# Softmax of the next attention step worked inside this step's block loop, with two buffers of probabilities

**Profiler page.** One profiled execution on the slowest core, in us unless ns is written; L12 is line 12 of the kernel. 1 busy time (PEld: TensorE's weight loads), 2 busy tenths in 40 slices (PEclk: granted clock), 3 DMA queues, 4 the chain that ended last, 5 costly groups with the idle time before them and its releaser, 6 DMA issues.

```text
span 1105.8 us, 16928 instructions
## 1 busy us (share of the span) xinstructions
PE 1043.2 (94%) x5272; PEld 836.7 (76%) x5272; DVE 834.2 (75%) x1640; ACT 626.4 (57%) x1175; POOL 562.9 (51%) x440
## 2 busy tenths in 40 slices
PE   6899999999989999999999999999999999999887
PEld 5667887878868787878877788787887878787675
DVE  6988768787767877787776876778777887768765
ACT  3444666556645566456654566555665556655554
POOL 2856644485354754467354664448535574446100
PEclk9999999999999999999999999999999999999999
DMA  6010100011000110001100011000110010000000
GB/s 201 29 29 20 49 29 1 1 30 39 29 3 1 58 36 4 2 20 39 39 1 3 20 49 29 1 1 27 42 29 1 1 58 20 1 11 20 9 21 19
DMA packets 33679, 28.22 MB, mean 26 GB/s; under 512 B 1840, under 2 KB 26928, under 8 KB 33584
## 3 DMA queue, kind: packets, MB, share of 16 engines
q1 hardware_dynamic: 32336, 25.43, 7.4%
q10 hardware_dynamic: 1248, 1.62, 0.4%
HBM read 24.95 MB, written 2.10 MB: 24 GB/s over the span
## 4 chain that ended last, share of the span: by engine, by line
PE 74%; DVE 15%; issue 6%; ACT 3%; DMA 0%; DVEq 0%; ACTq 0%
PE turn L1149 11%; PE ctx L1178 6%; PE proj L1009 6%; PE proj L1011 6%; PE proj L1010 6%; PE ctx L1182 6%; PE ctx L1180 6%; PE score L1037 5%; PE score L1039 5%; PE score L1038 5%; DVE probs L718 4%; PE ctx L981 4%; PE ctx L982 4%; PE ctx L983 4%; DVE neg_max L703 2%
## 5 line engine op out<-in xcount | busy, mean ns | idle before, releaser
L681 DVE TENSOR_TENSOR pT_lo<-turn,pT_hi 128x512 fp32r<-128x512 f32 x288 | 195.7, 689 | 119.8 <-ACT pT_hi L633 116.7
L551 ACT ACTIVATE probs<-score,neg_max 128x128 f32<-128x128 f32 (+7 forms) x256 | 189.6, 741 | 142.6 <-DVE neg_max L703 137.6
L633 ACT ACTIVATE pT_hi<-turn 128x512 fp32r<-128x512 f32 x288 | 168.0, 596 | 146.9 <-PE turn L1149 144.8
L1149 PE MATMUL turn<-ident,probs 128*128 128x128 f32 x1152 | 173.2, 278 | 30.3 <-DVE probs L718 16.4
L703 DVE TENSOR_REDUCE neg_max<-score 128x1 f32<-128x128 f32 (+7 forms) x256 | 194.0, 758 | 8.8
L440 POOL TENSOR_TENSOR rot<-rot,sin_sb 128x512 f32<-128x512 f32 x75 | 103.0, 1373 | 191.6 <-ACT rot L535 191.6
L1149 PEld LDWEIGHTS turn<-ident,probs 128*128 128x128 f32 x1152 | 130.7, 140 | 90.9 <-DVE pT_lo L681 34.5
L1009 PE MATMUL proj<-xT_hi,w_hi 128*128 128x512 f32 x372 | 153.6, 413 | 8.0 <-DVE straight L691 5.7
L437 POOL TENSOR_TENSOR straight<-straight,cos_sb 128x512 f32<-128x512 f32 x30 | 41.6, 1388 | 213.0 <-ACT rot L544 213.0
L1011 PE MATMUL proj<-xT_hi,w_lo 128*128 128x512 f32 x372 | 146.3, 393 | 0.0
L1010 PE MATMUL proj<-xT_lo,w_hi 128*128 128x512 f32 x372 | 146.2, 393 | 0.0
(11 more groups left out here) (96 smaller groups left out, 1900.7 us busy)
## 6 DMA issues: line engine op xcount, KB each, us to landing
wo_stage<-wo SPq DMA_DIRECT2D x32, 256.0 KB, 3.2
w_stage<-wq SPq DMA_DIRECT2D x32, 256.0 KB, 2.8
acc<-x SPq DMA_DIRECT2D x4, 512.0 KB, 6.2
w_stage<-wk SPq DMA_DIRECT2D x8, 256.0 KB, 3.0
w_stage<-wv SPq DMA_DIRECT2D x8, 256.0 KB, 3.4
out<-acc SPq DMA_DIRECT2D x8, 256.0 KB, 2.0
cos_sb<-cos_t ACTq DMA_DIRECT2D x1, 512.0 KB, 6.7
sin_sb<-sin_t ACTq DMA_DIRECT2D x1, 512.0 KB, 7.6
```

Of the source, the lines that this page charges most:

```text
L551: act.activation(probs[:, h, 0:w], score_ps[h % 2][:, b:b + w], ACT.Exp, bias=neg_max[:, h:h + 1], accum_out=row_sum[:, h:h + 1]).then_inc ...
L681: return dve.tensor_tensor(out_lo, src_ps, hi.bitcast(F32), ALU.subtract)
L1149: last = pe.transpose(turn_ps[(PRE_TURNS + u) % 2][:, h * P:(h + 1) * P], probs[:, h, t * P:(t + 1) * P], ident[:])
```

**Starting point.**

- time, median of 3 runs (lowest, highest): 1106.81 us (1106.61, 1108.78)
- span of the profiled execution: 1105.8 us
- TensorE (PE) busy over the span: 1043.2 us, 94%
- VectorE (DVE) busy: 834.2 us, 75%
- ScalarE (ACT) busy: 626.4 us, 57%
- GpSimd (POOL) busy: 562.9 us, 51%
- TensorE busy between 127 and 258 us: 127.16 of 131.00 us
- VectorE, ScalarE busy in the same stretch: 100.00, 77.07 us
- TensorE busy between 1044 and 1106 us: 49.97 of 62.00 us

**Task.**

```
xn = layernorm(x)                                   # 1024 x 512
q, k, v = xn@Wq + bq, xn@Wk + bk, xn@Wv + bv        # rope on q and k
for each group g (8) and head r in it (4):
    scores = q[g, r] @ k[g].T / sqrt(128)           # causal mask
    probs  = softmax(scores)
    ctx    = probs @ v[g]
out = x + ctx_all @ Wo + bo + ffn(xn)
```

**Patch.** There are two tensors of probabilities, used in turn by even and odd steps. The scores of step s+1 are issued at places between the blocks of step s (SCORE_AT, by number of blocks n), and so are its maxima, exponentials, reciprocals and normalisations (MAX_AT, EXP_AT, INV_AT, NORM_AT); a place from 0 to n-1 is a block, the next ones lie after the blocks. ScalarE normalises heads 0 and 1 in every step and VectorE heads 2 and 3. The gaps' projections come one step earlier. To make room, the two pairs of staging buffers for weights become one pair, and wo_hi and wo_lo have six slots where they had eight. Cut to its core:

```diff
-SPLIT_UNITS = {2: (0, 1), 3: (2, 3), 4: (4, 5)}
-SPLIT_WO = {4: 0, 5: 1, 6: 2, 7: 3}
+ACT_HEADS = 2
+SPLIT_UNITS = {1: (0, 1), 2: (2, 3), 3: (4, 5)}
+SPLIT_WO = {0: ((0, 2), (0, 3)), 4: ((1, 0),), 5: ((1, 1),)}
+SCORE_AT = {1: (0, 0, 2, 2), 2: (0, 0, 1, 3), 3: (0, 0, 1, 3), 4: (0, 0, 3, 4), 5: (0, 0, 3, 6), 6: (0, 0, 2, 4), 7: (0, 0, 3, 5), 8: (0, 1, 4, 9)}
+MAX_AT = {1: (0, 0, 1, 1), 2: (0, 0, 2, 2), 3: (0, 0, 3, 3), 4: (1, 2, 3, 4), 5: (0, 2, 4, 5), 6: (1, 1, 3, 5), 7: (0, 2, 4, 6), 8: (3, 3, 5, 9)}
+INV_AT = {1: (2, 2, 2, 3), 2: (1, 2, 2, 4), 3: (0, 1, 4, 4), 4: (2, 3, 4, 4), 5: (3, 4, 5, 5), 6: (2, 5, 7, 7), 7: (3, 4, 8, 8), 8: (4, 4, 8, 9)}
+EXP_AT = {1: (1, 1, 1, 1), 2: (1, 1, 3, 3), 3: (1, 1, 4, 4), 4: (2, 3, 4, 6), 5: (3, 4, 6, 6), 6: (2, 3, 5, 6), 7: (2, 4, 6, 7), 8: (4, 4, 6, 9)}
+NORM_AT = {1: (1, 1, 1, 1), 2: (2, 3, 3, 3), 3: (3, 4, 4, 4), 4: (3, 4, 6, 6), 5: (4, 5, 6, 6), 6: (4, 7, 8, 8), 7: (5, 6, 7, 7), 8: (7, 7, 8, 10)}
+FILL_C_AT = {1: 0, 2: 1, 3: 1, 4: 2, 5: 0, 6: 2, 7: 2, 8: 0}
...
-        probs = sb("probs", [P, R, S])
+        probs_even = sb("probs_even", [P, R, S - P])
+        probs_odd = sb("probs_odd", [P, R, S])
...
 # TensorE, one step
-                    pe.wait_ge(probs_done, early_index(it, ls + 1))
-                    early = [h for h in range(R) if h not in late_heads(ls)]
-                    for t in range(min(i + 1, 2)):
-                        turn(t, early)
-                    pe.wait_ge(late_probs_done, late_index(it, ls + 1))
-                    for t in range(min(i + 1, 2)):
-                        turn(t, late_heads(ls))
-                    fill(it, ls, "C", final)
+                    for t in range(min(n, 2)):
+                        turn(t)
                     v = v_turn(ls, final)
-                    for t in range(i + 1):
+                    for t in range(n):
+                        if t == FILL_C_AT[n]:
+                            fill(it, ls + 1, "C", final)
+                        scores_at(t)
...
-                        if t == i and not last_step:
-                            score(it, ls + 1, 0)
                         if t + 2 <= i:
                             turn(t + 2)
...
+                    scores_at(n)
                     if not last_step:
-                        score(it, ls + 1, 1)
-                        fill(it, ls + 1, "A", final)
-                        score(it, ls + 1, 2)
+                        fill(it, ls + 2, "A", final)
+                    scores_at(n + 1)
                     pe.wait_ge(ctx_lo_done, it * STEPS + ls + 1)
...
-                    output(gl, range(ahead))
+                    output(gl, range(R)).then_inc(out_projected, 1)
+                    scores_at(n + 2)
                     if not last_step:
-                        score(it, ls + 1, 3)
-                        if i % 2 == 1:
-                            fill(it, ls + 1, "B", final)
-                    output(gl, range(ahead, R)).then_inc(out_projected, 1)
-                    if i % 2 == 0:
-                        fill(it, ls + 1, "B", final)
+                        fill(it, ls + 2, "B", final)
+                    scores_at(n + 3)
...
 # VectorE, one step
+                    def softmax_at(place):
+                        for h in range(R):
+                            if MAX_AT[n][h] == place and not last_step:
+                                row_max(it, ls + 1, h)
+                        for h in range(R):
+                            if INV_AT[n][h] == place and not last_step:
+                                invert(it, ls + 1, h)
...
-                        if not in_final:
-                            next_weights(it, ls, t)
-                        if job and t == min(i, C_TAKE + 2) and job[2] != V_UNIT:
-                            times_cos(it, *job)
+                        next_weights(it, ls, t, in_final)
+                        if c_job and t == COS_C_AT[n] and c_job[2] != V_UNIT:
+                            times_cos(it, *c_job)
+                        softmax_at(t)
...
-                        score_part(it, ls + 1, final)
+                    softmax_at(n)
+                    if not last_step:
+                        a_job = ended_job(ls + 2, "A", final)
+                        if a_job and a_job[2] != V_UNIT:
+                            times_cos(it, *a_job)
+                    softmax_at(n + 1)
                     add_output(it, ls)
+                    softmax_at(n + 2)
```

More of the change, by code:

```diff
@@ L56 @@
 V_TURN_STEPS = (1, 5)
-CTX_EARLY = 6
-SWAP_FROM = 0
-C_TAKE = 1
 ROWS_BLOCK = 2
-ACT_NORM = 4
-SPLIT_UNITS = {2: (0, 1), 3: (2, 3), 4: (4, 5)}
-SPLIT_WO = {4: 0, 5: 1, 6: 2, 7: 3}
+ACT_HEADS = 2
+SPLIT_UNITS = {1: (0, 1), 2: (2, 3), 3: (4, 5)}
+SPLIT_WO = {0: ((0, 2), (0, 3)), 4: ((1, 0),), 5: ((1, 1),)}
+STAGED_LOADS = UNITS + R
+SCORE_AT = {1: (0, 0, 2, 2), 2: (0, 0, 1, 3), 3: (0, 0, 1, 3), 4: (0, 0, 3, 4), 5: (0, 0, 3, 6), 6: (0, 0, 2, 4), 7: (0, 0, 3, 5), 8: (0, 1, 4, 9)}
[4 more added lines that the diff above has]
+FILL_C_AT = {1: 0, 2: 1, 3: 1, 4: 2, 5: 0, 6: 2, 7: 2, 8: 0}
+TAKE_C_AT = {1: (0, 0), 2: (0, 1), 3: (2, 2), 4: (2, 2), 5: (0, 2), 6: (5, 5), 7: (3, 4), 8: (2, 4)}
+SWAP_AT = {1: (0, 0), 2: (0, 1), 3: (2, 2), 4: (1, 1), 5: (2, 3), 6: (1, 4), 7: (2, 4), 8: (1, 2)}
+COS_C_AT = {1: 0, 2: 0, 3: 2, 4: 2, 5: 4, 6: 2, 7: 4, 8: 2}
 def gap_job(ls, gap, final=False):
@@ L150, in half_slot, with wo_slot @@
     return 2 if c else gl % 2
[L153 to L178, removed]
+def wo_slot(gl, h):
+    return gl % 2 * 2 + h if h < 2 else 2 + h
 def score_base(i):
@@ L233, in build @@
         w_lo = sb("w_lo", [P, UNITS, KT, D], F32R)
[L234 to L237, removed]
+        wo_hi = sb("wo_hi", [P, 6, HID], F32R)
+        wo_lo = sb("wo_lo", [P, 6, HID], F32R)
+        stage = sb("stage", [P, 2, HID])
         cos_sb = sb("cos_sb", [P, S])
@@ L264, in build @@
         gate_inv = sb("gate_inv", [P, NT])
[L265 to L272, removed]
+        xn = probs_odd[:, 0, :].rearrange("p (b d) -> p b d", b=2)
+        xT_f = probs_odd[:, 1, :].rearrange("p (b k t) -> p b k t", b=2, k=KT)
+        low = probs_odd[:, 2, :].rearrange("p (n e) -> p n e", e=ER)
+        lowT = probs_odd[:, 3, :].rearrange("p (n t) -> p n t", t=P)
+        bo_sb = probs_even[:, 2, P:P + HID]
+        aw_sb = probs_even[:, 3, P:P + KT * (ER + E)].rearrange("p (k e) -> p k e", k=KT)
         bt_sb = vT[:, :]
@@ L287, in build @@
         bt_loaded, bo_loaded = sem("bt_loaded"), sem("bo_loaded")
-        w_loaded = [sem("w_loaded0"), sem("w_loaded1")]
-        wo_loaded = [sem("wo_loaded0"), sem("wo_loaded1")]
+        stage_loaded = [sem("stage_loaded0"), sem("stage_loaded1")]
         out_stored = sem("out_stored")
@@ L340, in build, with probs_of, unit_stage, stage_count @@
         block = ctx.enter_context(nc.Block())
-        def probs_sem(ls, h):
-            return late_probs_done if h in late_heads(ls) else probs_done
+        def probs_of(ls):
+            return probs_odd if ls % 2 else probs_even
+        def unit_stage(u):
+            return stage[:, u % 2].rearrange("p (k d) -> p k d", k=KT)
+        def stage_count(n, k):
+            return (n * STAGED_LOADS // 2 + k // 2 + 1) * 16
         def job_ps(it, gl, c, unit):
@@ L362, in load_unit @@
                 col = g * (R * D) + (u - Q_UNIT) * D if u >= Q_UNIT else g * D
-                sp.dma_start(w_stage[:, u % 2], view[:, :, bass.ds(col, D)]).then_inc(w_loaded[u % 2], 16)
+                sp.dma_start(unit_stage(u), view[:, :, bass.ds(col, D)]).then_inc(stage_loaded[u % 2], 16)
             def load_wo(g, h):
-                sp.dma_start(wo_stage[:, h % 2, :], wo[bass.ds(g * (R * D) + h * D, D), :])\
-                    .then_inc(wo_loaded[h % 2], 16)
+                sp.dma_start(stage[:, h % 2, :], wo[bass.ds(g * (R * D) + h * D, D), :])\
+                    .then_inc(stage_loaded[h % 2], 16)
             def load_x(c):
@@ L385, in _ @@
             sp.dma_start(bt_sb, b_t).then_inc(bt_loaded, 16)
-            for h in range(2, R):
-                sp.wait_ge(wo_split, h - 1)
+            for h in range(R):
+                if h < 2:
+                    sp.wait_ge(w_split, UNITS - 1 + h)
+                else:
+                    sp.wait_ge(wo_split, h - 1)
                 load_wo(0, h)
@@ L395, in one_pass @@
                     for u in range(UNITS):
-                        sp.wait_ge(w_split, it * (UNITS * PAIR) + UNITS * (gl + 1) + u - 1)
+                        if u < 2:
+                            sp.wait_ge(wo_split, it * (R * PAIR) + R * gl + R - 1 + u)
+                        else:
+                            sp.wait_ge(w_split, it * (UNITS * PAIR) + UNITS * (gl + 1) + u - 1)
                         load_unit(it * PAIR + gl + 1, u)
                     for h in range(R):
-                        sp.wait_ge(wo_split, it * (R * PAIR) + R * (gl + 1) + h - 1)
+                        if h < 2:
```

(141 more changed lines are left out.)

19 lines of the change are left out of this document (6 added, 13 removed).

**Predicted.** The prediction took TensorE to bound the kernel where the change acts: 1107 us less 26 us off its path plus 10 us of new waits gave 1091 us, between 1071 and 1114 us.

**Outcome.** New time over old: 0.975, so faster.

The changed kernel takes 1080.16 us (median of 4 runs, 1078.69 to 1082.62) against 1107.06 us for the kernel before: a ratio of 0.975, 95% interval 0.9728 to 0.9772. It is 26.9 us faster.

The account below looks back on a forecast made before the run.

Parts of the forecast that it names:

- TensorE's waits for probabilities at a step's start: Start of a step: first transposes would find their probabilities ready, taking about 15.7 us off TensorE's path.
- The waits of the transposes for pT_lo: At the seams between steps: some 4 us of TensorE's waits for pT_lo would go.
- Neither is the bound: VectorE 75% and ScalarE 57% busy: moving 64 normalisations from VectorE to ScalarE alone would gain nothing.
- the relief: VectorE loses 64 of 192 normalisations, at 0.70 us at most 45 us; ScalarE gains about as much.
- New stalls inside the blocks: Loop over blocks: maxima and exponentials between copies feeding ctx matmuls add 0.3 us in half of 64 steps, 10 us.
- The sum: Whole kernel: 1107 us less 26 us off TensorE's path plus 10 us of new waits gives 1091 us.
- The last group, counted at 5 us: Last stretch, without projections to fill with: scores covering the first blocks would save 5 us.
- The way to the other side: Each of 64 steps stalls ctx matmuls 0.7 us, 45 us against 26 saved: 1126 us; chance of slower 0.22.

**Why the prediction was right, and where it missed.**

The forecast was 1091 us, range 1071 to 1114; the kernel took 1080.16 us, 26.9 us (2.5%) less than before. Direction and range held.

**The cause.** Two parts together make the gain, and neither makes it alone. Sending the normalisations of heads 0 and 1 of the short steps to ScalarE took the old kernel from 1107 to 1097.84 us. Working the next step's softmax among the blocks (with the projections a step earlier, shared weight staging and head 3 normalised in one piece), with the old split of the normalisations, took 1120.62 us, slower than before. Both together took 1080.16 us: 27 us saved where the single effects, 10 saved and 13 lost, would sum to a loss of 3. In the traces the gain is at the transposes: counted from the start of one matmul to the start of the next, less the usual time of such a pair (an estimate), they came 55.7 us late in all before and 13.4 us after, while all other matmuls came 16 us later than before. Two reservations: the places of the interleaving were laid out for the new split, and with the old split no other places were tried; and the interleaving was never run without the earlier projections, which alone made the old kernel some 40 us slower, so what each of these two is worth inside the change stays open.

**TensorE's waits for probabilities at a step's start would go (15.7 us).** Nearly right by the list of waits: 12.0 us went, 3.7 us stayed. The waits of the transposes for pT_lo, counted at 4 us for the long stretch, went there altogether (6.7 us).

**"Neither is the bound (75% and 57% busy), so this alone is worth nothing."** This is the step that failed. It judged the shift of 64 normalisations from VectorE to ScalarE by how busy the two engines are. That shift was worth 10 us in the old kernel, and taking it away from the changed kernel cost 40 us. The prediction had read TensorE's waits for pT_lo and for the cos product from the trace, but let the relief shorten none of them; yet VectorE's list is in order, and whatever comes late on it (the cos product, ctx_lo, pT_lo) holds TensorE in its turn. In the run without the relief these three waits together rose from 18.1 us (11.2, 5.9 and 1.0) to 44.1 us (21.9, 11.6 and 10.6). A maximum more in each step of the changed kernel cost 17 us, with VectorE at 75%.

**The relief was priced at 45 us of VectorE's time, 0.70 us each.** That size held: VectorE was 45.8 us less busy in the old kernel with the new split, and 51.9 us less in the changed kernel than with the old split. ScalarE, said to gain about as much, gained 29.5 and 28.0 us. So the two reliefs are nearly the same size, and TensorE got back 10 us of the one and 40 us of the other; the waits above suggest that the difference lies in what stood behind these instructions on VectorE's list, which no run tested by itself. The average of 0.70 us hides two durations. With the softmax among the blocks and the old split, the 128x384 normalisations took this (busy us, mean ns):

```profile
L715 DVE TENSOR_SCALAR probs_even<-probs_even,row_inv 128x384 f32<-128x384 f32 x32 | 39.1, 1222 | 1.1
```

in the old kernel this, with all heads of the step, and then with heads 2 and 3 alone under the new split:

```profile
L718 DVE TENSOR_SCALAR probs<-probs,row_inv 128x384 f32<-128x384 f32 x32 | 21.2, 662 | 1.1
```

```profile
L722 DVE TENSOR_SCALAR probs<-probs,row_inv 128x384 f32<-128x384 f32 x16 | 6.7, 421 | 0.6
```

On ScalarE the shape takes a steady time, here in the changed kernel:

```profile
L563 ACT ACTIVATE probs_even<-probs_even,row_inv 128x384 f32<-128x384 f32 x16 | 9.8, 610 | 0.0
```

Beside an idle GpSimd the four shapes of these 64, 128, 256, 384 and 512 columns wide, took 0.29, 0.35, 0.42 and 0.48 us, 25 us for all 64; the rest of the 46 and 52 us is time in which a GpSimd instruction held them up (an estimate, the difference of these numbers). The Trainium skill, "SBUF — State Buffer", section "Who interferes with whom", says that GpSimd and VectorE share a pair of ports, that `tensor_scalar` can use it, and that whichever begins first keeps it for its whole instruction. The trace agrees: a 128x256 normalisation takes 0.35 us beside an idle GpSimd, and 1.23 us when it begins 0.22 us into a GpSimd instruction of 1.29 us.

**New stalls inside the blocks would cost 10 us.** By the list of waits the size held and the place did not. The ctx matmuls waited no longer for pT_lo (2.9 us before, 2.5 after, in the long stretch). The new waits were for the cos product, 5.7 to 11.2 us, which the prediction had as staying, and for ctx_lo in the last group, 1.4 to 5.9 us: 10.0 us together. By the estimate from starts, all matmuls other than the transposes came 16 us later.

**The sum.** 26 us saved less 10 us of new waits is 16 us; TensorE's idle time fell by 15.0 us, and the kernel gained 26.9 us. Both terms were too small, since both were read as idle time, and the first part of a delay is recorded as busy time of the matmul before it: one of 512 columns is recorded as 0.39 us long, while the next of its kind starts 0.23 us after it. TensorE's busy time fell by 11.3 us with the same 5272 matmuls; by the estimate from starts 11.1 us of that are such parts of delays. Counted from start to start, the transposes came 42 us less late, where 26 us were forecast, and the rest 16 us later, where 10 us were forecast; the difference is about the 26.3 us by which the span fell.

**The last group, counted at 5 us,** gave 8.5 us by its own length, partly because 12 of its matmuls had been done ahead. With the new split alone it took 118.9 us, against 111.8 us in the changed kernel, so the interleaving is what shortens it. That fits its trace: no projections are left there, and scores now fill the gap between the first transposes and the ctx matmuls, where the old kernel waited 5.0 us for pT_lo.

**The way to the other side,** every step stalled by a maximum among the blocks, did not come about. With the old split the kernel took 1120.62 us, near the 1126 us of that forecast, but by another way: the normalisations and not the maxima made the delay, and against the changed kernel it lay in the steps of one, two and eight blocks, not in each of the 64.

**What to carry to other kernels.**

An engine that is 75% busy and works its list in order can set the pace as much as the one at 94%: before calling a relief worthless, look at what stands behind the relieved instructions on the list and who waits for it. Price an instruction by its duration at the moment at which the new order puts it, not by its mean, where another engine can block it. Where the next matmul starts before the recorded end of the last, read a delay from the starts and not from the idle time. When work is spread into a tight loop and also moved between engines, test both parts alone: here one of them alone was a loss.

**What the runs showed of the hardware.**

The 128x256 float32 normalisation (`tensor_scalar`, SBUF to SBUF) on VectorE took 0.35 us with GpSimd idle and 1.23 and 1.26 us under GpSimd instructions of 1.29 us, ending about 0.15 us after them. For 128x384 the mean was 421 ns in one order of the work and 1222 ns in another. A matmul of 512 columns is recorded as 0.39 us long while the next of its kind starts 0.23 us after it, so a delay of some 0.42 us showed as 0.27 us of idle time. ScalarE's same operation took 498 ns for 128x256 and 610 ns for 128x384 with GpSimd about as busy (562 us), so ScalarE, slower at best, was the faster place for it. How much of the relief's 40 us is due to the blocking is not shown: by the estimate above it held up these 64 instructions by some 27 us, but in the old kernel by some 21 us, where the relief was worth 10 us; and a run with GpSimd's work moved out of the way was not made.
